# Linear-attention queries made in the projection loop and kept node by node, in a graph layer

### What is the reference?

```python
xn = _layernorm(x)                                   # x: 6250 nodes x 256
# graph part: mean over the neighbours (106250 edges)
gnn = xn @ W1.T + b1 + mean_of_neighbours(xn) @ W2.T + b2
# linear attention, 8 heads of 32
q = elu(xn @ Wq.T) + 1;  k, v = xn @ Wkv.T;  k = elu(k) + 1
k_sum = k.sum(nodes)
D_inv = 1 / maximum(einsum('hnd,hd->hn', q, k_sum), 1e-6)
context = einsum('hnd,hne->hde', k, v)
mix = (einsum('hnd,hde->hne', q, context) * D_inv) @ Wproj.T + bproj
x = x + gnn + mix
x = x + expert_ffn(_layernorm(x))                    # 32 experts, the best one for each node
```

### Which lines change?

Queries are projected in the first loop from the same split rows as keys and values (six more matmuls for each slice), put through their activation there and kept as `qf_all`, 125 x 50 x 256, where `xnT` was. In the second loop the denominators are products with the keys' sum, summed by head on VectorE; 16 reciprocals for a pair of slices replace 500; the scaled queries are transposed by TensorE and copied by ScalarE; VectorE adds the attention straight from PSUM. The normalisation of the first loop moves from VectorE to ScalarE, for two slices at a time, with their variances' roots also taken in pairs; `values` becomes one operation in place of two; the bias is added later, during the neighbour sums. The lead `AHEAD` of routing over the slices goes from 4 to 1 with other lags, the first six slices of x are loaded ahead, and the router's weights are loaded at the start.

```diff
-AHEAD = 4
+AHEAD = 1
+EARLY = 6
...
+def of_pair(work):
+    def both(s, par):
+        if par:
+            work(s)
+    return both
...
-        xnT = pb("xnT", [128, 2, N])
+        qf_all = pb("qf_all", [NB, NS, D])
...
# sync
+            for a, b in HALVES:
+                sp.dma_start(x_sb[a:b, 0:EARLY, 0:D], x_v[a:b, 0:EARLY]).then_inc(s_in0, 16)
             sp.dma_start(bias_sb[:], bias3.rearrange("a d -> () a d").to_broadcast([128, 3, D])).then_inc(s_w, 16)
+            sp.dma_start(wp_sb[:], wproj.rearrange("(c p) o -> p c o", p=128)).then_inc(s_w, 16)
             for a, b in HALVES:
-                sp.dma_start(x_sb[a:b, :, 0:D], x_v[a:b]).then_inc(s_in, 16)
+                sp.dma_start(x_sb[a:b, EARLY:NS, 0:D], x_v[a:b, EARLY:NS]).then_inc(s_in, 16)
+            sp.dma_start(rw_sb[:], rw.rearrange("(c p) o -> p c o", p=128)).then_inc(s_rt, 16)
+            sp.dma_start(rb_sb[:], rb.rearrange("n -> () n").to_broadcast([128, NE])).then_inc(s_rt, 16)
...
             sp.wait_ge(v_at, G)
-            sp.dma_start(rw_sb[:], rw.rearrange("(c p) o -> p c o", p=128)).then_inc(s_rt, 16)
-            sp.dma_start(rb_sb[:], rb.rearrange("n -> () n").to_broadcast([128, NE])).then_inc(s_rt, 16)
# gpsimd
-                gp.tensor_scalar(ve[:, par:par + 1], mv[:, par, 1:2], EPS, None, ALU.add).then_inc(p_ve, 1)
+                gp.tensor_scalar(ve[:], mv[:, :, 1:2].rearrange("p t a -> p (t a)"), EPS, None, ALU.add).then_inc(p_ve, 2)
...
-                gp.tensor_tensor(rs[:, par:par + 1], ve[:, par:par + 1], mhalf[0:NB], ALU.pow).then_inc(v_rs, 1)
-            def add_bias(s, par):
-                gp.wait_ge(v_xn, s + 1)
-                gp.tensor_tensor(x_sb[:, s, 0:D], x_sb[:, s, 0:D], bias[0:NB], ALU.add).then_inc(p_b, 1)
+                gp.tensor_tensor(rs[:], ve[:], mhalf[0:NB].to_broadcast([NB, 2]), ALU.pow).then_inc(v_rs, 2)
...
+            def add_exponents(s, par):
+                gp.wait_ge(a_qx, s + 1)
+                gp.wait_ge(a_qp, s + 1)
+                gp.tensor_tensor(qf_all[:, s, :], qf_all[:, s, :], qx[:, par], ALU.add).then_inc(p_qf, 1)
...
-                for k, t in enumerate((vd, vs)):
-                    col = t[:, bass.ds(g * GC, GC)].rearrange("p (a c) -> p a c", a=1).to_broadcast([128, NI, GC])
-                    gp.tensor_tensor(vals[par][:, k], ohI[par].rearrange("p (i c) -> p i c", c=GC), col, ALU.mult).then_inc(p_val, 1)
+                gp.tensor_tensor(vals[par], own, col, ALU.mult).then_inc(p_val, 1)
...
-            run_mixed(gp, [(0, NG, values), (AHEAD, NS, root1), (AHEAD + 1, NS, add_bias), (AHEAD + 3, NS, add_root)], AHEAD + 6)
+            run_mixed(gp, [(AHEAD, NS, of_pair(root1)), (0, NG, values), (AHEAD + 4, NS, add_root), (AHEAD + 4, NS, add_exponents)], AHEAD + 7)
...
-                for step in range(G + 4):
-                    if step < G:
-                        q_add(step, step % 2)
-                    for g in range(step * 2, min(step * 2 + 2, NG)):
-                        window(g)
-                    if step >= 4:
-                        add_attention(step - 4, step % 2)
+                for g in range(NG):
+                    window(g)
...
+                if g + 2 < G:
+                    with gp.If(fast == 1):
+                        add_bias(g + 2)
# scalar
+            def norm(s):
+                act.wait_ge(v_nm, s + 1)
+                wait(act, pe_tr, s - 1)
+                for t in range(2):
+                    act.activation(xn[:, t], x_sb[:, s - 1 + t, 0:D], ACT.Identity, bias=nm[:, t:t + 1], scale=rs[:, t:t + 1]).then_inc(a_xn, 1)
...
-                act.copy(xnT[:, :, bass.ds(s * NB, NB)], half).then_inc(a_xt2, 1)
...
+                act.wait_ge(pe_q, s + 1)
+                wait(act, p_qf, s - 1)
+                act.activation(qx[:, par], ps[0:NB, 0, 256:512], ACT.Relu, scale=-1.0).then_inc(a_ql, 1)
...
+                act.activation(qf_all[:, s, :], ps[0:NB, 0, 256:512], ACT.Relu).then_inc(a_qp, 1)
+                act.wait_ge(a_rl, s + 1)
+                act.activation(kx[:, par], kx[:, par], ACT.Exp, scale=-1.0).then_inc(a_kx, 1)
+                act.wait_ge(a_ql, s + 1)
+                act.activation(qx[:, par], qx[:, par], ACT.Exp, scale=-1.0).then_inc(a_qx, 1)
...
-            run_mixed(act, [(2, NG, store_slots), (AHEAD + 1, NS, xt_high), (AHEAD + 2, NS, kv_act)], AHEAD + 6)
+            run_mixed(act, [(AHEAD + 1, NS, of_pair(norm)), (2, NG, store_slots), (AHEAD + 3, NS, kv_act), (AHEAD + 2, NS, xt_high)], AHEAD + 7)
...
+                act.copy(qsT[:, par].rearrange("p c n -> p (c n)"), ps[:, 2 + par, 0:500]).then_inc(a_qt, 1)
# tensor
+                project(ps[0:NB, 0, 256:512], par, wq_h, wq_l).then_inc(pe_q, 1)
...
-            run_mixed(pe, [(2, NG, route), (AHEAD + 4, NS, context), (AHEAD + 1, NS, tr), (AHEAD + 2, NS, kvyz), (0, NG, ranks)], AHEAD + 6)
+            run_mixed(pe, [(2, NG, route), (AHEAD + 5, NS, context), (AHEAD + 3, NS, kvyz), (AHEAD + 2, NS, tr), (0, NG, ranks)], AHEAD + 7)
...
-            run(pe, G, [(0, q), (3, att), (1, den)], peel=6)
+            run(pe, G, [(2, att), (0, turn_queries)], peel=8)
# vector
-            def norm(s, par):
...
+            def less_mean(s):
+                v.wait_ge(v_rs, s + 1)
+                wait(v, a_xn, s - 1)
+                v.scalar_tensor_tensor(nm[:], mv[:, :, 0:1].rearrange("p t a -> p (t a)"), -1.0, rs[:], ALU.mult, ALU.mult).then_inc(v_nm, 2)
...
-            run_mixed(v, [(AHEAD + 1, NS, norm), (1, NG, pick_rank), (0, NG, hot_block), (1, NG, sum_rank), (AHEAD, NS, stats1),
-                          (0, NG, count_own), (AHEAD + 1, NS, xt_low), (AHEAD, NS, stats2), (1, NG, hot_rank),
-                          (AHEAD + 3, NS, keys)], AHEAD + 6)
+            run_mixed(v, [(AHEAD + 1, NS, of_pair(less_mean)), (AHEAD, NS, stats1), (1, NG, pick_rank), (AHEAD, NS, stats2),
+                          (AHEAD + 3, NS, xt_low), (0, NG, hot_block), (1, NG, sum_rank), (AHEAD + 4, NS, keys), (0, NG, count_own), (1, NG, hot_rank)], AHEAD + 7)
...
-            run(v, G, [(0, q_scale)])
+            def weigh(g, par):
+                v.tensor_tensor(pr[:, par], of_group(g), ks_b.rearrange("p (a d) -> p a d", a=1).to_broadcast([NB, 2, D]), ALU.mult).then_inc(v_pr, 1)
+            def add_heads(g, par):
+                v.wait_ge(v_pr, g + 1)
+                v.tensor_reduce(den[:, par].rearrange("p t h -> p (t h)"), pr[:, par].rearrange("p t (h d) -> p (t h) d", d=DH),
+                                mybir.AxisListType.X, ALU.add).then_inc(v_rd, 1)
+            def bounded(g, par):
+                v.wait_ge(v_rd, g + 1)
+                v.tensor_scalar(den[:, par], den[:, par], 1e-6, None, ALU.max).then_inc(v_mx, 1)
+            def invert(g, par):
+                v.wait_ge(v_mx, g + 1)
+                v.reciprocal(rden[:, par], den[:, par]).then_inc(v_rc, 1)
+            def scale(g, par):
+                v.wait_ge(v_rc, g + 1)
+                wait(v, pe_qt, g - 1)
+                v.tensor_tensor(qs[:, par].rearrange("p t (h d) -> p (t h) d", d=DH), of_group(g).rearrange("p t (h d) -> p (t h) d", d=DH),
+                                rden[:, par].rearrange("p t (h a) -> p (t h) a", a=1).to_broadcast(heads), ALU.mult).then_inc(v_qs, 1)
+            def add_attention(g, par):
+                v.wait_ge(pe_at, g + 1)
+                pair = x_sb[:, bass.ds(g * 2, 2), 0:D]
+                v.tensor_tensor(pair, pair, ps[0:NB, 6 + par, :].rearrange("p (t d) -> p t d", t=2), ALU.add).then_inc(v_at, 1)
+            run(v, G, [(0, weigh), (1, invert), (4, add_attention), (0, add_heads), (1, scale), (0, bounded)], peel=8)
...
# start of the neighbour sums: the waits for p_k and s_rt move behind the first block
```

More of the change, by code:

```diff
@@ L63, in static @@
                 work(step - lag, (step - lag) % 2)
+    assert peel >= max(lag for lag, _, _ in stages) + 2
     for step in range(peel):
@@ L119, in gps_layer @@
         cols = sb("cols", [128, 2, NG])
+        bias = sb("bias", [128, D])
+        rw_sb = sb("rw_sb", [128, 2, NE])[:]
+        rb_sb = sb("rb_sb", [128, NE])[:]
         routing = ExitStack()
@@ L125, in rt @@
             return routing.enter_context(nc.sbuf_tensor(name, shape, dt))[:]
-        blk, vs, vd, rank = (rt(n, [128, EC], BF16) for n in ("blk", "vs", "vd", "rank"))
+        blk, rank = (rt(n, [128, EC], BF16) for n in ("blk", "rank"))
+        vds = rt("vds", [128, 2, EC], BF16)
+        vd, vs = vds[:, 0], vds[:, 1]
         nobody = rt("nobody", [128, XR])
@@ L151, in gps_layer @@
         rs = rt("rs", [NB, 2])
+        nm = rt("nm", [NB, 2])
         xn = rt("xn", [NB, 2, D])
@@ L156, in gps_layer @@
         kf = rt("kf", [NB, 2, D])
+        qx = rt("qx", [NB, 2, D])
         vv = rt("vv", [NB, 2, D + 2])
@@ L179, in gps_layer @@
         w_raw = prep.enter_context(nc.sbuf_tensor("w_raw", [128, 2, 2, 2 * D], F32))
+        wq_raw = prep.enter_context(nc.sbuf_tensor("wq_raw", [128, 2, D], F32))
         prep.close()
```

(173 more changed lines are left out.)

31 lines of the change are left out of this document (13 added, 18 removed).

### Where does the old version spend its time?

How to read it: one execution, slowest core, us unless ns; L and a number is a source line. 1 busy time by engine, 2 the same in 40 slices (tenths; PEclk the granted TensorE clock), 3 DMA queues, 4 the chain that set the end, 5 groups by cost and what they waited for, 6 DMA issues and landing times.

```text
span 1497.8 us, 34456 instructions
## 1 busy us (share of the span) xinstructions
PE 1343.1 (90%) x9886; PEld 1193.9 (80%) x9886; DVE 1177.1 (79%) x4174; ACT 658.9 (44%) x1382; POOL 671.8 (45%) x852
## 2 busy tenths in 40 slices
PE   0689999999899689999999999999999999994995
PEld 0467777777677578999999999999999999993774
DVE  6979999997599797788887778888778888863774
ACT  0133333334344374444444444444444444441773
POOL 4779988897498840211221121122112112112776
PEclk9989999999899989999999999999999999995998
DMA  9940000000111100000000000000000000014561
GB/s 193 251 110 21 21 21 21 21 17 24 36 56 53 48 2 1 8 7 7 7 14 7 7 7 7 7 7 14 7 7 7 7 7 7 14 46 147 181 179 41
DMA packets 61923, 61.45 MB, mean 41 GB/s; under 512 B 22569, under 2 KB 56321, under 8 KB 61692
## 3 DMA queue, kind: packets, MB, share of 16 engines
q1 hardware_dynamic: 49149, 41.20, 11.0%
q0 software_dynamic: 12736, 19.80, 4.4%
HBM read 30.97 MB, written 34.04 MB: 43 GB/s over the span
## 4 chain that ended last, share of the span: by engine, by line
PE 59%; POOL 13%; DVE 11%; issue 10%; DMA 3%; DVEq 1%; POOLq 1%; SPq 1%; ACT 0%; ACTq 0%
PE ps L864 20%; PE ps L865 20%; PE ps L854 9%; POOL vals L437 3%; PE ps L774 3%; POOL ve L415 2%; POOL y_raw L469 2%; PE ps L757 2%; POOL qf L458 2%; PE ps L989 1%; DMA y_table<-yz 1%; DVE prod L1065 1%; DVE ohs L1176 1%; POOL rs L418 1%; PE ps L998 1%
## 5 line engine op out<-in xcount | busy, mean ns | idle before, releaser
L864 PE MATMUL ps<-y_hi,cnt_T 128*126 128x258 f32 x2600 | 700.1, 302 | 7.6 <-DVE x_sb L1187 7.6
L865 PE MATMUL ps<-y_lo,cnt_T 128*126 128x256 f32 x2600 | 645.9, 281 | 0.0
L682 ACT CAST cnt_T<-ps 128x512 fp32r<-128x512 f32 x650 | 379.1, 587 | 421.3 <-PE ps L854 418.5
L864 PEld LDWEIGHTS ps<-y_hi,cnt_T 128*126 128x126 f32 x2600 | 488.7, 188 | 17.0 <-DVE x_sb L1187 10.4
L865 PEld LDWEIGHTS ps<-y_lo,cnt_T 128*126 128x126 f32 x2600 | 488.2, 188 | 0.0
L1176 DVE TENSOR_SCALAR ohs<-iota_b,cols 128x256 bf16<-128x256 bf16 x1300 | 382.2, 294 | 0.0
L1175 DVE TENSOR_SCALAR oht<-iota_b,cols 128x128 bf16<-128x128 bf16 x1300 | 333.2, 257 | 8.5 <-PE ps L854 2.6
L854 PE MATMUL ps<-ohs,oht 128*128 128x256 bf16 x1300 | 251.1, 278 | 10.2 <-DVE ohs L1176 8.6
L543 POOL TENSOR_SCALAR fve<-x_sb 125x1 f32<-125x1 f32 x50 | 13.7, 274 | 339.9 <-DVE x_sb L1202 339.9
L757 PEld LDWEIGHTS ps<-vals,ohr 128*128 128x128 bf16 x832 | 82.5, 149 | 52.0 <-issue 39.9
L757 PE MATMUL ps<-vals,ohr 128*128 128x50 bf16 x832 | 92.0, 281 | 33.2 <-DVE ohr L1079 33.2
(11 more groups left out here) (194 smaller groups left out, 2194.8 us busy)
## 6 DMA issues: line engine op xcount, KB each, us to landing
tokens_in<-nobody SPq DMA_DIRECT2D x2, 5200.0 KB, 42.6
xs<-tokens_in SPq DMA_DIRECT2D x40, 260.0 KB, 3.0
y_table<-yz SPq DMA_DIRECT2D x50, 125.0 KB
x_sb<-in_x SPq DMA_DIRECT2D x1, 5600.0 KB
y_raw<-in_w SPq DMA_DIRECT2D x1, 2088.1 KB
y_raw<-in_w SPq DMA_DIRECT2D x1, 2048.0 KB
out<-ys,xs POOLq DMA_INDIRECT x80
y_raw<-y_table,window_ix POOLq DMA_INDIRECT x52, 2.7
```

Of the source, the lines that this page charges most:

```text
L682: act.copy(cnt_T[par][:].rearrange("p t h n -> p (t h n)"), ps[:, par, :]).then_inc(a_cn, 1)
L864: pe.matmul(ps[0:NB + 1, 2 + h, 0:D + 2], w, y_hi[:, g, :], start=(first and t == 0), stop=False)
L865: mm = pe.matmul(ps[0:NB + 1, 2 + h, 0:D], w, y_lo[:, g, :], start=False, stop=(last and t == 1))
```

### How long did it take before?

| what | value |
|---|---|
| time before | 1504.55 us (1499.52 to 1504.81) |
| the profiled execution: time, span | 1499.58 us, 1497.8 us |
| busy, PE / PEld / DVE / ACT / POOL | 1343.1 / 1193.9 / 1177.1 / 658.9 / 671.8 us |
| granted TensorE clock, mean | 0.967 |

### What was predicted before the run?

The prediction took VectorE to set the attention stage's pace and TensorE to bound the projection loop after the change; +15 - 41 - 6 - 4 = -36 us gave 1468 us, range 1446 to 1492.

### Did it help?

The edit saved 3.8% of the run time.

The kernel now takes 1445.34 us (median of four runs, 1443.84 to 1447.08) against 1504.03 us before (median of four), a ratio of 0.9616 with a 95% interval of 0.9593 to 0.9639: 59 us less, 3.8%. The profiled execution has a span of 1445.1 us against 1497.8 us.

The account below looks back on a forecast made before the run.

Parts of the forecast that it names:

- The period of the attention stage before, 4.86 us a pair, is set by VectorE and its reciprocal of 3.28 us: Attention stage before: VectorE sets 4.86 us a pair, by a 3.28 us reciprocal of 500 elements and two 0.68 us passes.
- its 41 us: Attention stage: twenty-five pairs, each 1.66 us shorter, save 41 us.
- A pair of about 3.2 us after: Attention stage after: VectorE's four passes of 512 elements, 0.7 us each, and two tiny ones take about 3.2 us a pair.
- The projection loop ends 15 us later, bound by TensorE at about 6.3 us a step: Projection loop: six more matmuls, 0.72 us, about eat TensorE's wait; step about 6.3 us, stage ends about 15 us later.
- The loop starts earlier, but its third slice's copy still stands behind the zero fill in the store queue: Projection loop: starts two or three steps earlier, but the third node's copy stands until 90.53 us, so that wait stays.
- About 4 us because the neighbour sums no longer wait for the late load of the router's weights: Start of the aggregation after the attention stage: no waiting for a late load, saving about 4 us.
- About 6 us because query matmuls and exponents no longer fill the pipeline of the attention stage: Attention stage: query matmuls and exponents no longer fill its pipeline, saving some 6 us.

### Why was the prediction right in its direction and wrong in its reason?

The forecast was 1468 us, 36 us less, with a range of 1446 to 1492 us; the measured time is 1445.34 us, 59 us less, at the low end of that range. Its direction and the stage that gives the time were right.

The main cause of the outcome: in the attention stage a pair of slices went from 4.86 to 2.57 us, and the stage from 148.1 to 82.3 us, because the change took work from the three engines that stood there almost equally full (GpSimd 4.86 us a pair, VectorE 0.15 us short of that, TensorE 4.26 us once the other two were out of its way). It took two additions from GpSimd's list, which had held the pace (the chain of waits before, cut to a stretch of three pairs, has only GpSimd's gathers and additions and their issue in it); the 3.28 us reciprocal from VectorE; and the query and denominator matmuls from TensorE.

- *The period of the attention stage before, 4.86 us a pair, is set by VectorE and its reciprocal of 3.28 us.* This step failed. With the reciprocal cut to 16 columns and nothing else, the kernel before took 1505.35 us against 1501.34 us: the pair stayed with GpSimd's list, at 5.13 us. With GpSimd's additions cut too it fell to 4.26 us, held by TensorE, and the kernel to 1475.77 us; with four of a pair's ten matmuls left out on TensorE as well, to 3.23 us and 1456.91 us. The short reciprocal is still needed: the kernel after with the long one put back took 1518.52 us, more than before the change. What GpSimd's additions alone would have given, with the long reciprocal, was not run; VectorE's three passes of 3.28, 0.68 and 0.68 us argue for no more than about 0.2 us a pair. That the forecast still named the right stage and came within 23 us is in part luck: its 41 us hold only if GpSimd's two additions go as well, and it has no term for them. The same change took them away.
- *A pair of about 3.2 us after.* The pace after is VectorE's, as said, but at 2.57 us: four passes of 512 elements were taken at 0.7 us each and run 0.55 to 0.60 us apart, and the two tiny ones, taken at some 0.4 us, take 0.24. That is 25 x 0.6, some 15 us; with the projection loop, 7 us less late than forecast, it makes the 23 us between forecast and time.
- *The projection loop ends 15 us later, bound by TensorE at about 6.3 us a step.* It ended 7.8 us later. The step (6.26 us on average over two, 6.32 before) was met, its reason only by half: TensorE was full, but so was VectorE. Leaving out four of the six new matmuls of a slice gave 1450.28 us, no gain, and in about every second step TensorE then waited some 0.5 us or more for VectorE. VectorE had given away its normalisation, 0.71 us and about 0.6 us of waiting a step, and lost it again: its rank comparison went from 1.51 to 2.19 us and its scan from 1.05 to 1.36 us, though neither was changed. Shortening GpSimd's routing values as well brought the comparison to 1.56 us and the kernel to 1421.18 us: VectorE's comparison was held up beside GpSimd's work. The scan stayed at 1.27 us. Most of the lateness is the last slices: before, the projections of the last four started 5.08, 3.65 and 3.22 us apart, because they ran without routing; now they run beside it, 6.48, 6.17 and 5.77 us apart.
- *The loop starts earlier, but its third slice's copy still stands behind the zero fill in the store queue.* Right in the time: the copy ran at 91.08 us (before 90.53), so the earlier start gave nothing. No run changed the fill.
- *About 4 us because the neighbour sums no longer wait for the late load of the router's weights.* Right: from the end of the last attention addition to the first count matmul it was 6.2 us and is 2.6 us.
- *About 6 us because query matmuls and exponents no longer fill the pipeline of the attention stage.* It agrees with what is left: of the stage's 65.8 us, 25 pairs of 2.29 us less make 57.3 and the load 3.6, which leaves 4.9 us. No run took this term by itself.

### What carries over to other kernels?

Before a long operation is called the pace of a loop, add up each engine's list over one period, issue time included, and read the chain of waits cut to that stretch: here it named GpSimd alone, and the engine with the 3.28 us operation was 0.15 us short of full. Where several engines stand close to one another, shortening one operation can give nothing and putting it back in the finished kernel can cost the whole gain (here 73 us), so a change has to be priced by the engine that is left fullest after it. The next wall can stand as close: GpSimd's 52 gathers, some 2.6 us for two, now end only 7 us before the last attention addition; what a still faster VectorE would win beyond that was not run. Time freed on VectorE beside a busy GpSimd can be taken back by its own instructions growing longer; price it from rows in which both run.

### What did the runs show of the hardware?

VectorE's operations on two operands in SBUF and GpSimd's operations held one another up. The clearest row: a multiplication of 500 elements that takes 0.68 us was recorded with 3.38 us while GpSimd ran two additions of 1.29 and 1.25 us back to back, and it ended some 0.5 us after the second. The rank comparison of 2048 elements, bf16, took 1.22 us where GpSimd stood idle (at 377.11 us of the kernel after) and up to 2.68 us beside GpSimd's routing values. It goes both ways: GpSimd's additions of 256 elements took 0.73 us alone and up to 1.72 us beside that comparison. The 3.28 us reciprocal of the kernel before, with one operand, did not do this: both GpSimd additions ran beside it in 1.28 and 1.25 us.

The Trainium skill, in "SBUF — State Buffer", section "SBUF: two separate sides", says that VectorE and GpSimd share one port pair as an exclusive lock: a VectorE operation with two SBUF inputs and a GpSimd operation that reads SBUF contend, whichever starts first has the pair for the whole instruction, and the other "fully blocks". The trace agrees in the blocking: the multiplication's 3.38 us cover both of GpSimd's additions, and only some 0.5 us of it lie behind them. On who comes first it does not settle the matter: the multiplication is recorded from 442.69 us, before the first addition at 443.05, and yet neither addition grew. A gather ran until 443.04 us; whether that held the pair is not shown.

Shortening GpSimd's routing values was run only together with fewer query matmuls, so how much of its 29 us the values would give alone stays open.
